# A query bias moved from a one-row TensorE product to VectorE, and tanh over eight tiles, between two graph attentions

### What is the reference?

```python
h = jnp.maximum(_layernorm(x, axis=-1), 0.0)
# second layer
neib_att = jnp.tanh(neigh @ Wn1 + bn1) @ Wn2 + bn2
value = neigh @ Wv + bv
x_att = jnp.tanh(h @ Wx1 + bx1) @ Wx2 + bx2          # Wx1: 256 x 32
ws = jnp.einsum('nh,mh->nm', x_att, neib_att)
ws = jax.nn.leaky_relu(ws, negative_slope=0.01)
ws = jnp.where(adj > 0, ws, -9e15)
ws = jax.nn.softmax(ws, axis=1)
out = jnp.concatenate([h @ Wfx + bfx, ws @ value], axis=1)   # Wfx: 256 x 128
```

### What does the change do?

The one-row bias product is gone. ScalarE copies the 32 query columns out as they are, VectorE adds the bias over eight tiles at a time, and ScalarE takes the tanh over eight tiles: three parts at tile 30, the fourth after the last tile. The split of the keys into three moves from the start of the second attention to the end of this stage, in four parts of eight tiles, into a region of its own. Two small loads of the bias row are gone.

```diff
@@ after0, TensorE
                     nc.tensor.matmul(out[:, 0:HID + OUT1], hT[i][:, 0:P], m.Wxf[:, 0, :], start=True, stop=False)
-                    nc.tensor.matmul(out[:, 0:HID], m.ones[0:1, :], m.bias_x[:, 0:HID], start=False, stop=False)
                     nc.tensor.matmul(out[:, 0:HID + OUT1], hT[i][:, P:2 * P], m.Wxf[:, 1, :], start=False, stop=True).then_inc(q["product"], 1)
@@ after0, ScalarE
-                    nc.scalar.activation(m.row1[:, T * KEY:T * KEY + HID], out[:, 0:HID], ACT.Tanh).then_inc(q["hid_done"], 1)
+                    nc.scalar.activation(m.row1[:, T * KEY:T * KEY + HID], out[:, 0:HID], ACT.Copy)
                     nc.scalar.activation(fx[:, T * OUT1:(T + 1) * OUT1], out[:, HID:HID + OUT1], ACT.Copy).then_inc(q["fx_done"], 1)
+
+                def tanh_of(k):
+                    act.wait_ge(q["hid_biased"], k + 1)
+                    nc.scalar.activation(hidden(k), hidden(k), ACT.Tanh).then_inc(q["hid_done"], 1)
...
                     if T:
                         out_of(T - 1)
+                    if T == NT - 2:
+                        for k in range(parts - 1):
+                            tanh_of(k)
                 out_of(NT - 1)
+                tanh_of(parts - 1)
@@ after0, VectorE
+                def split_of(k):
+                    dve.wait_ge(q["hid_done"], k + 1)
+                    w = each * KEY
+                    keys = m.row1[:, k * w:(k + 1) * w].rearrange("p (t w) -> p t w", w=KEY)
+                    parted = m.own1[:, k * 3 * w:(k + 1) * 3 * w].rearrange("p (t k w) -> p t k w", t=each, k=3)
+                    s.done(split3(nc, s, keys, parted, rest[:, 0:w].rearrange("p (t w) -> p t w", w=KEY)))
+                    s.wait()
+
                 for k in range(parts):
                     dve.wait_ge(q["fx_done"], (k + 1) * each)
+                    nc.vector.tensor_tensor(hidden(k), hidden(k), for_tiles(m.bias_x_rows[:, 0:HID]), ALU.add).then_inc(q["hid_biased"], 1)
                     s.done(nc.vector.tensor_tensor(own, own, for_tiles(m.bias_x_rows[:, HID:HID + OUT1]), ALU.add))
                     s.wait()
                     s.done(nc.vector.tensor_tensor(mine, mine, own, ALU.add))
+                    if k == parts - 1:
+                        for j in range(parts):
+                            split_of(j)
@@ attend, VectorE, before the first pass
-                    s.done(split3(nc, s, by_tile(own_table), split_view(own_s, NT, own_width), by_tile(m.gathered_rows[:, 0:NT * own_width])
-                                  if folded else by_tile(cur_rest[:, :])))
-                    s.wait()
+                    if not folded:
+                        s.done(split3(nc, s, by_tile(own_table), split_view(own_s, NT, own_width), by_tile(cur_rest[:, :])))
+                        s.wait()
```

More of the change, by code:

```diff
@@ L955, in late_loads @@
             (m.bias_x_rows[:, HID:HID + OUT1], a["L1_gnn_bfx"][None, :].broadcast_to([P, OUT1])),
-            (m.bias_x[0:1, 0:HID], a["L1_gnn_bx1"][None, :]), (m.bias_x[0:1, HID:HID + OUT1], a["L1_gnn_bfx"][None, :]),
             (m.norm[:, 0:D], a["L0_gnn_gamma"][None, :].broadcast_to([P, D])),
@@ L962, in late_loads @@
     return wide, thin
-LATE_LOADS = 16
+LATE_LOADS = 14
 def fold_late_weights(nc, m, pe, psum):
@@ L1102, in attend @@
         cur_rest = sb("cur_rest", [P, NT * heads])
-        own_s = of_work(NT * ow3, BF16) if folded else sb("own_s", [P, NT * ow3], BF16)[:, :]
+        own_s = m.own1 if folded else sb("own_s", [P, NT * ow3], BF16)[:, :]
         if folded:
@@ L1825, in after0 @@
     names = ["normed", "squared", "tree", "row_sum", "mean_sums", "var_ready", "root_ready", "h_ready", "turned", "hT_ready",
-             "product", "hid_done", "fx_done", "rows_clear"]
+             "product", "hid_biased", "hid_done", "fx_done", "rows_clear"]
     q = {n: sem("a0_" + n) for n in names}
@@ L1848, in after0, with hidden @@
         tree = m.gathered_rows
+        rest = sb("rest", [P, each * KEY])
+        def hidden(k):
+            return m.row1[:, k * each * KEY:(k + 1) * each * KEY].rearrange("p (t w) -> p t w", w=KEY)[:, :, 0:HID]
         def of_group(t, g):
@@ L2281, in build @@
         m.norm = keep("norm", [P, 2 * D])
-        m.bias_x = keep("bias_x", [1, OUT1 + HID])
         m.bias_2 = keep("bias_2", [1, D])
@@ L2303, in build @@
                 m.rows1 = second.enter_context(nc.sbuf_tensor("l1_rows", [P, PASS * ROW1], F32))
+                m.own1 = m.acc[:, NT * D // 2 + P:NT * D // 2 + P + NT * 3 * KEY // 2].bitcast(BF16)
                 g1 = Gathers(nc, second, sem, "l1", edges, table1, ROW1, [rows_of1(c, 1)[:, 0, :] for c in range(PASS)])
```

### What did one profiled run look like?

The page is one execution under the profiler, slowest core; times in us unless marked ns, Lnnn a source line. Parts: engine busy times, 40 slices in busy tenths (PEclk is TensorE's granted clock), DMA queues, the critical chain, the costliest instruction groups (busy, mean ns, idle before and its releaser), DMA issues. The chain is left out here.

```text
span 1165.5 us, 15208 instructions
## 1 busy us (share of the span) xinstructions
PE 649.5 (56%) x3198; PEld 478.6 (41%) x3198; DVE 721.1 (62%) x1734; ACT 419.7 (36%) x937; POOL 474.4 (41%) x589
## 2 busy tenths in 40 slices
PE   0187676664123771684898447256788564097330
PEld 0165444443112441342686235144567443066330
DVE  3678999999735775897733746366634555711117
ACT  0279777773026030021554542141544001284000
POOL 1134445545652373038820017500017773067760
PEclk9988777777555775697555555565889677588555
DMA  6957798981351121001100002100123221000003
GB/s 258 426 193 262 300 370 320 357 344 52 76 138 29 34 77 42 0 8 44 36 15 1 1 8 47 39 1 1 73 87 89 78 78 39 1 4 2 1 0 144
DMA packets 41682, 118.73 MB, mean 102 GB/s; under 512 B 19449, under 2 KB 29152, under 8 KB 36328
## 3 DMA queue, kind: packets, MB, share of 16 engines
q1 hardware_dynamic: 17080, 79.02, 17.5%
q0 software_dynamic: 19168, 30.18, 9.5%
q10 hardware_dynamic: 5328, 8.39, 2.0%
HBM read 107.20 MB, written 15.71 MB: 105 GB/s over the span
## 5 line engine op out<-in xcount | busy, mean ns | idle before, releaser
L1039 POOL DMA_INDIRECT l_rows<-table,l_rec_next x80 | 103.0, 1287 | 128.4 <-PE bank L1315 105.0
L1576 POOL DMA_INDIRECT far_rows<-table,l_rec x64 | 65.7, 1026 | 139.2 <-issue 139.2
L1714 POOL DMA_INDIRECT far_rows<-table,l_rec x80 | 82.8, 1035 | 73.3 <-issue 73.3
L1506 DVE TENSOR_TENSOR acc<-acc,bank 128x264 f32 (+1 forms) x160 | 56.9, 356 | 32.0 <-PE bank L1315 25.2
L1039 POOL DMA_INDIRECT hbuf<-table,l_rec_next x48 | 48.9, 1020 | 57.2 <-PE bank L1315 38.4
L671 POOL DMA_DIRECT2D table<-row x32 | 18.0, 563 | 115.0 <-ACT row L455 67.2
L1608 PE MATMUL bank<-far_rows,l_place 128*128 128x256 f32 x128 | 44.6, 522 | 33.6 <-DVE acc L1653 18.9
L1653 DVE TENSOR_TENSOR acc<-acc,bank 128x256 f32 x80 | 33.6, 420 | 41.5 <-issue 21.9
L1811 DVE TENSOR_TENSOR l_masked<-l_hot,far_rows 128x128 f32<-128x128 f32 x20 | 5.2, 292 | 85.8 <-DMA far_rows<-table,l_rec 85.5
L567 PE MATMUL bank<-W0T,row 128*128 128x272 f32 x128 | 49.3, 523 | 13.1 <-ACT row L457 13.1
L1775 PE MATMUL bank<-l_masked,far_rows 128*128 128x32 f32 x160 | 31.5, 367 | 43.7 <-DVE l_masked L1811 43.7
(11 more groups left out here) (347 smaller groups left out, 2035.3 us busy)
## 6 DMA issues: line engine op xcount, KB each, us to landing
adj_rows<-in_adj_dram SPq DMA_DIRECT2D x12, 2048.0 KB, 12.3
hbuf<-in_adj_dram SPq DMA_DIRECT2D x8, 2048.0 KB, 10.4
acc<-in_adj_dram SPq DMA_DIRECT2D x8, 2048.0 KB, 11.8
gathered_rows<-in_adj_dram SPq DMA_DIRECT2D x4, 2048.0 KB, 7.6
table<-row POOLq DMA_DIRECT2D x32, 136.0 KB, 6.7
nT<-_L_gnn_neigh_turned_dram ACTq DMA_DIRECT2D x16, 256.0 KB, 12.9
x<-in_x_dram ACTq DMA_DIRECT2D x3, 1024.0 KB, 10.5
table<-far_rows SPq DMA_DIRECT2D x3, 1024.0 KB, 3.8
```

Of the source, the lines that this page charges most:

```text
L1039: self.nc.gpsimd.indirect_dma_start(self.chunks[c], None, self.table[:, :], bass.IndirectOffsetOnAxis(ap=self.rec[:, c, W_J:W_J + 1].bitca ...
L1506: nc.vector.tensor_tensor(mine, mine, bank_sum[c % 4][:, 0:hw], ALU.add).then_inc(q["merged"], 1)
L1576: nc.gpsimd.indirect_dma_start(G[j][:, u * D:(u + 1) * D], None, table[:, :], bass.IndirectOffsetOnAxis(ap=rec[:, u, W_J:W_J + 1].bitcast( ...
L1714: nc.gpsimd.indirect_dma_start(G[:, j * GROUP + u:j * GROUP + u + 1], None, table[:, :], bass.IndirectOffsetOnAxis(ap=rec[:, u, W_J:W_J + ...
```

### What were the times without the change?

| what | value |
|---|---|
| time, median of 3 runs | 1166.77 us (1166.74 to 1167.72) |
| the profiled execution's own time | 1167.17 us |
| its span | 1165.5 us |
| busy share PE / DVE / ACT / POOL | 56% / 62% / 36% / 41% |
| 580 to 600 us: PE, DVE, ACT busy of 20 us | 19.80, 11.43, 12.02 us |
| 600 to 620 us: PE, DVE, ACT busy of 20 us | 19.80, 9.20, 11.67 us |
| granted TensorE clock in both stretches | 0.50 |

### What was predicted before the run?

The prediction took TensorE to bound the loop over the tiles, busy 19.80 of 20 us at clock 0.50. Its terms, -17.9 - 1.5 + 1.4 + 1.5 = -16.5 us, gave 1150.3 us, range 1143 to 1157 us.

### What happened to the run time?

The edit saved 2.9% of the run time.

| | before | after |
|---|---|---|
| time, median of 4 runs | 1166.91 us | 1132.24 us (1131.96 to 1137.01) |
| the profiled execution's own time | 1167.17 us | 1137.01 us |
| its span | 1165.5 us | 1135.4 us |
| TensorE's instructions | 3198 | 3134 |
| granted clock, 560 to 605 us | 0.50 | 0.88 |

The ratio is 0.9711, 95% interval 0.9685 to 0.9737: 34.7 us off the median, against 16.5 forecast, and outside the stated range. The profiled execution of the changed kernel was the slowest of its four, so the two profiled executions account for 30.2 us, and the other 4.5 us are seen in no trace. One execution of the kernel with the one-row product in every second tile, further down, took 1225.45 us at a mean granted clock of 0.547, where its other three had 0.698 to 0.703, and is left out of the comparisons.

A forecast was written before the change was run, and what follows sets the result against it.

The forecast's parts named there:

- The product's slot is 0.56 us a tile: Loop over the tiles: removing the one-row product saves 0.56 us a tile, nothing more from its neighbours; 32 tiles give 17.9 us.
- More gain if the one-row product also held up the weight loads beside it: Loop over the tiles: a way to gain more than the sum, through weight loads beside the one-row product; no size given.
- The clock: TensorE in the loop: granted clock 0.50, with the tile's period falling from about 2.36 to 1.80 us.
- ScalarE keeps up: Loop over the tiles: ScalarE has some 1.15 us of work a tile and keeps up with the 1.80 us period.
- Tanh and table loads out of the loop, 1.5 us gained: ScalarE in the loop: tanh and 1.28 us table reloads leave, mostly hidden behind TensorE; 1.5 us gained.
- The stop at tile 30, 1.4 us lost: Tile 30: ScalarE's table load and three tanhs precede its last copy, queued TensorE work covers about half; 1.4 us lost.
- Bias add and the split in four, 1.5 us lost: After the last product, on VectorE: split from about 4.05 to 5.2 us, bias add 0.35 us; 1.5 us lost.
- All of it comes through: Behind the loop: the second attention's gathers have landed before the loop ends, so the full 16.5 us shows in the time.
- The feared loss to a clock that follows time: Later attention: starting earlier leaves more matmuls at 0.50; taking back 19 us gives 1169 us; chance of slower by over 0.2%, 0.03.

### Why was the prediction wrong?

The main cause of the 34.7 us is the one-row bias product: taken out of the old kernel with nothing else changed, it gave 31.4 us (1136.7 us against 1168.1), and with a one-row product put back into the changed kernel the whole gain was gone (1170.6 us). It cost a tile of the loop 0.86 us at the same clock, and with it in every tile TensorE stayed at a granted clock of 0.50 (1.2 GHz).

- **The product's slot is 0.56 us a tile: right as read, wrong as a price.** The step that failed is the next one, that the wide products beside it, at 0.68 and 0.69 us, would stay as they were. They fell to 0.54 us each. The two distances that looked like these products' own length were made by the small product between them. It should have been doubtful: 160 columns took 0.68 us where the transposes' 128 took 0.43, and 0.43 scaled by the columns is 0.54 (an estimate from that duration). At the low clock that is 31 x 0.86 = 26.7 us for the 31 periods of the loop, where 17.9 us was forecast. A product of full height and 32 columns at the same place cost 0.42 us a tile, so about half of the 0.86 goes with the height of one row.
- **"More gain if the one-row product also held up the weight loads beside it": named as a possibility, without a price, and this is what the traces show.** In the old kernel the weight loads of the one-row product and of the wide one behind it began 0.01 us ahead of their products; with a full-height product in its place they began 0.27 and 0.06 us ahead. This goes with 0.14 us ahead of the one-row product and 0.28 us in its own slot beyond the full-height one; why the loads come late is open. The Trainium skill's page "TensorEngine Tiling (Array Packing)", section "Key Properties", says that changing the tiling mode drains TensorE. If a one-row product counts as such a change, the trace agrees, with the same 0.14 and 0.28 us; no run here shows that it counts as one.
- **The clock: not foreseen as a gain.** It was taken to stay at 0.50 in this loop, and named only as a danger behind it. With the product out the granted clock rose to 1.00 after three tiles, and a tile went from 1.50 to 1.01 us. Of the 33.9 us that the loop lost, 26.7 us are the slots and neighbours above; most of the other 7 us is what the higher clock gave beyond the new stops of 6.4 us in all (an estimate, by difference). The profile's busy share did not announce it: the old loop was busy for 74.41 of 75 us at 0.50. The runs differ in what a tile takes at the low clock. The clock stayed at 0.50 with 2.36 us a tile (one-row products) and 2.77 us (three small full-height ones), and it rose with 1.50 us, with 1.92 us (one small full-height one), and with one-row products in every second tile. The Trainium skill's page "TensorE: Matmul & The Clock Gate", section "Part 1: The HAM clock gate", has the slow clock as the default state, which activity releases. Here 75 us with TensorE recorded as busy for 74.41 us did not release it.
- **"ScalarE keeps up": right only while the clock is low.** At 1.01 us a tile others set the pace three times. TensorE stood still for 1.46 and 2.92 us for the layer norm of the next eight tiles, and 2.06 us at tile 30. The clock stayed at 1.00 through the first stop; after the second it was 0.50 for about 3.4 us (worked out from the clocks of the stretches from 582 to 588 us). The loop took 41.4 us; 31 periods of 1.01 us would be 31.
- **Tanh and table loads out of the loop, 1.5 us gained: it depends on the clock.** With the bias product alone removed the loop took 45.8 us, and 41.4 us with the rest of the change. With a one-row product put back into the changed kernel the loop was only 0.3 us shorter than the old one. Against the gain stands the end of the stage.
- **The stop at tile 30, 1.4 us lost:** it was 2.06 us.
- **Bias add and the split in four, 1.5 us lost:** the stage's end grew by 2.2 us against the old kernel and by 2.65 us against the one with the bias product alone removed. The quartered split took 6.4 us against 4.05: parts of 264 columns took 0.29 and 0.43 us where a quarter of the old 0.71 and 1.26 us is 0.18 and 0.32. This term was too small.
- **All of it comes through: right.** From the attention's first copy to the end the two traces take 520.84 and 520.90 us. The feared loss to a clock that follows time didn't come.

With the one-row product put back, all the rest of the change costs 2.3 us of the stage; without it, it gains 1.7 us by the traces. Which of the two it is depends on whether TensorE is slow enough to hide ScalarE's work, and the times don't resolve the gain. The profiled execution of the changed kernel took 1137.0 us and its other runs 1132; what made that difference is open. Open is also whether a loop with no one-row product, but with the same 2.36 us a tile, would have stayed at the low clock.

### What carries over to other kernels?

When TensorE limits a loop, look at a small product's neighbours too: compare each start-to-start distance with that of another matmul, scaled by the columns, and suspect that what is left over belongs to the small product beside it. A bias by a one-row product cost more than its own slot here, 0.86 us a tile, while VectorE added the same bias for eight tiles in 0.42 us. Where TensorE is busy all the time at a granted clock of 0.50, a removed instruction may give more than its slot, as the clock may rise; try it. Once it does, look for the next engine, as a stop may take the clock away again: one of 2.92 us did here, one of 1.46 us did not.

### What did the runs show of the hardware?

- A matmul busy share of 99% (74.41 of 75 us) went with 1.2 GHz throughout the old loop, and 15.00 of 15 us with three short products in each tile likewise.
- After a stop of 2.92 us the granted clock fell to 0.50, and it was back at 1.00 about 3.4 us later (an estimate from the clocks of three stretches). With the bias product alone taken out, the clock fell during or just after each of three stops of 2.9 us.
- At a granted clock of 0.50 a product of one row and 32 columns took 0.56 us to the next start and one of 128 rows and 32 columns 0.28 us. Three of 128 rows and 4 columns took 1.14 us together, 0.38 each, so that fewer columns saved nothing.
- At a granted clock of 0.50 the same two f32 products of 160 columns started 0.54 us apart. One took 0.68 us to the next start when it stood behind a small product of either height or ahead of a one-row one, and kept its 0.54 us ahead of a small product of full height.
- The weight loads of a one-row product and of the product behind it began 0.01 us ahead of their products, those around a full-height product 0.27 and 0.06 us ahead.
